# Weighted sums of an attention over 25,088 keys in runs of eight score slots, and the context's low part in the staged block

## The chip, the cores and the metric

One Trainium2 chip, one core of it. The metric is the device time of one execution in microseconds (us). The kernel before takes 2219.5 us (median of three executions, 2218.13 to 2221.45).

## The reference, cut to what matters

One layer works on 256 query tokens of width 512. It has a cross attention over a context of 25,088 rows, a convolution with a scan and a gated feed-forward part, and a routed attention part. Only the cross attention is touched here:

```python
qh = split_heads(q @ w_q.T + b_q)           # 16 heads of 32
kh = split_heads(k @ w_k.T + b_k)           # k = v = ctx, 25,088 rows of 512
vh = split_heads(v @ w_v.T + b_v)
attn = softmax(qh @ kh.T / sqrt(32))
out = (attn @ vh) @ w_o.T + b_o
```

All is float32. To run products on TensorE in its one-pass 32-bit form (`float32r`), each operand of a product is split into a rounded high part and the rest, its low part, and three products (high·high, low·high, high·low) are summed.

## The kernel before

The context comes in 49 blocks (`NB`) of 512 keys (`BLK`). While the attention works on block b, the keys and values of block b+1 are projected, and the context of block b+2 is loaded and split. All engines run hand-written programs in a fixed order, with semaphores between them.

**TensorE.** `attend_block` (L644) runs for one block through four groups g of four heads each. A group has four score slots s, one for each 128 keys. In the order of the code a group is: the scores of two slots (8 matmuls, `scores`, L594), one value projection of the next block (12 matmuls, L564), the scores of the other two slots, one key projection of the next block (12 matmuls, L567), and the weighted sums of the group's four slots (`weighted_sum`, L606; 16 matmuls in plain float32, which the trace records as 32, each on a 32-column strip of the array). In the text S, V, K and W stand for a pair of score slots, a value projection, a key projection and a run of weighted sums; so a group is S V S K W. The last block has no projections: two score slots and two weighted sums take turns (L648).

**ScalarE.** `exp_block` (L930) takes the exponential of each slot (L899) into one of four buffers `probs[:, s % 4]`, which is free again when the weighted sum and the running sum of the slot four before are done (L897, L898). After every fourth slot it makes the high part of a key projection (`key_hi`, L906) and, where there is a block to load, one quarter of the high part of the context of block b+2 (`context_hi`, L928). The first quarter of a block waits for the load of that block to land.

**VectorE.** `sum_block` (L1144) adds each slot's exponentials to a running sum (L1116), adds the bias to the values (L1108), makes the low part of the keys (L1101), and after every fourth slot one quarter of the context's low part (`context_lo`, L1141).

**SyncE's queue.** `move_block` (L380) issues, for block b: the load of block b+2 into `staging[b % 2]` (1 MB, L383), which may start when block b has been split; then two times 12 transfers of 128 KB that stack the key parts of block b+1 in the form that `scores` reads (`stack_keys`, L366). The first twelve wait for two key projections of block b+1, the second twelve for all four. The queue is in program order, so the load for b+2 stands behind the second twelve of the move before.

**GpSimd** splits blocks 0 and 1 at the start (`split`, L451) and waits before block 1 until the sample scores are made (`sampled`, L473), as these read the padded queries `q_pad`, which lie where block 1's parts go.

High and low parts of two blocks lie in `c_sb` (`ctx_split`), 8192 columns; `staging` holds two raw blocks. The tail's weights `wup` are loaded into the place of `c_sb` after the last projections (L395).

Of the kernel before, what the change touches and what calls it, by code (L numbers as in the profile page):

```python
# [40 lines left out]
LOOPS = (NB - 3) // 2  # L41
assert 2 * LOOPS + 3 == NB
STACK = 3 * DH + 1
STACK_DMAS = 3 * HG
# [39 lines left out]
def perceiver_layer(nc, x_d, ctx_d, wq_d, wk_d, wv_d, wo_d, rows_d, small_d, wgate_d, wup_d, wdown_d, wproj_d, oproj_d,  # L84
                    out_d):
    with ExitStack() as es:
# [55 lines left out]
        acc = arena[:, 4096:8192].rearrange("p (h q) -> p h q", h=HEADS)  # L142
        probs = arena[:, 8192:12288].rearrange("p (s h q) -> p s h q", s=4, h=HG)

# [9 lines left out]

        q_pad = c_sb[:, 1].rearrange("p s c n -> p (s c n)").rearrange("p (h q) -> p h q", h=HEADS)
        q_pad_again = stk[:, :, 0:T]
# [184 lines left out]
        def _(sp):  # L341
# [27 lines left out]
            def move(r):  # L369
# [17 lines left out]
                over_blocks(sp, move_block)  # L387
                sp.wait_ge(ctx_lo_done, CT * (r.past + NB))
# [49 lines left out]
        def _(pool):  # L438
# [12 lines left out]
            def split(r, b):  # L451

                pool.wait_ge(ctx_loaded[b[1]], 16 * (b[0] + r.past_loads[b[1]] + 1))
                for c in range(CT):
                    pool.tensor_tensor(c_sb[:, b[1], 0, c], staging[:, b[1], c], ones[:, 0:1].to_broadcast([P, BLK]),
                                       ALU.mult).then_inc(ctx_hi_done, 1)
                for c in range(CT):
                    pool.wait_ge(ctx_hi_done, CT * r.count(b) + c + 1)
                    pool.tensor_tensor(c_sb[:, b[1], 1, c], staging[:, b[1], c], c_sb[:, b[1], 0, c].bitcast(F32),
                                       ALU.subtract).then_inc(ctx_lo_done, 1)  # L460
# [11 lines left out]
            pool.memset(acc, 0.0).then_inc(acc_zeroed, 1)  # L472
            pool.wait_ge(sampled, G)  # L473
            split(first_run, (0, 1))

            with general_path(pool):
# [4 lines left out]
                def round_all(b, first):  # L481
                    pool.wait_ge(all_loaded, 16 * b + 16)
                    if not first:
                        pool.wait_ge(khat_made, G * b)
                    round_to(c_sb[:, 0, 0], staging[:, 1]).then_inc(all_rounded, 1)
                over_all(pool, round_all)
# [47 lines left out]
        def _(pe):  # L534
# [24 lines left out]
            def project(r, b, kind, n, bank):  # L559

                terms = [(w, s, c) for w, s in ((0, 0), (1, 0), (0, 1)) for c in range(CT)]
                for i, (w, s, c) in enumerate(terms):
                    if kind == "V":
                        mm = pe.matmul(ps[:, bank, :], c_sb[:, b[1], s, c, n * P:(n + 1) * P], w_sb[:, 2 + w, c, :],  # L564
                                       start=(i == 0), stop=(i == len(terms) - 1))
                    else:
                        mm = pe.matmul(ps[:, bank, :], w_sb[:, w, c, n * P:(n + 1) * P], c_sb[:, b[1], s, c, :],  # L567
                                       start=(i == 0), stop=(i == len(terms) - 1))
# [30 lines left out]
            def weighted_sum(r, b, s):  # L599
# [5 lines left out]
                for j in range(HG):  # L605
                    mm = pe.matmul(ps[j * DH:(j + 1) * DH, 4 + g // 2, (g % 2) * T:(g % 2 + 1) * T],  # L606
                                   v_sb[:, b[1], kt, (HG * g + j) * DH:(HG * g + j + 1) * DH],
                                   probs[:, s % 4, j, :], start=False, stop=False, skip_group_check=True)
                mm.then_inc(pv_done, 1)
# [30 lines left out]
            def attend(r):  # L640
# [3 lines left out]
                def attend_block(b, first, last, load):  # L644
# [11 lines left out]
                    for g in range(G):  # L656
# [43 lines left out]
            with general_path(pe):  # L700
                def scores_all(b, first):

                    pe.wait_ge(all_rounded, b + 1)
                    for g in range(G):
                        if not (first and g < 2):
                            pe.wait_ge(khat_copied, G * b + g - 1)
                        for c in range(CT):
                            mm = pe.matmul(ps[:, 6 + g % 2, :], w_kh[:, c, g * P:(g + 1) * P], c_sb[:, 0, 0, c, :],
                                           start=(c == 0), stop=(c == CT - 1))
# [166 lines left out]
        def _(act):  # L876
# [16 lines left out]
            def exps(r, b, s, first):  # L893
                n = SLOTS * r.count(b) + s
                act.wait_ge(s_made, n + 1)
                if not (first and s < 4):
                    act.wait_ge(pv_done, n - 3)  # L897
                    act.wait_ge(summed, n - 3)  # L898
                act.activation(probs[:, s % 4], ps[:, 2 * (s % 2):2 * (s % 2) + 2, :], ACT.Exp,  # L899
                               scale=SCALE).then_inc(exp_done, 1)  # L900
# [18 lines left out]
            def attend(r):  # L919
                def context_hi(b, c, first):  # L920

                    if c == 0:
# [3 lines left out]
                        if first:  # L926
                            act.wait_ge(ctx_lo_done, CT * (r.past + 2))
                    act.activation(c_sb[:, b[1], 0, c], staging[:, b[1], c], ACT.Copy).then_inc(ctx_hi_done, 1)  # L928
# [131 lines left out]
        def _(v):  # L1060
# [49 lines left out]
            def sum_exps(r, b, s, first):  # L1110
# [3 lines left out]
                if not (first and s == 0):  # L1114
                    v.wait_ge(summed, n)
                v.tensor_tensor(acc[:, HG * g:HG * (g + 1), :], acc[:, HG * g:HG * (g + 1), :], probs[:, s % 4],  # L1116
                                ALU.add).then_inc(summed, 1)
# [17 lines left out]
            def attend(r):  # L1135
                v.wait_ge(acc_zeroed, r.before + 1)

                def context_lo(b, c):

                    v.wait_ge(ctx_hi_done, CT * (r.count(b) + 2) + c + 1)  # L1140
                    v.tensor_tensor(c_sb[:, b[1], 1, c], staging[:, b[1], c], c_sb[:, b[1], 0, c].bitcast(F32),  # L1141
                                    ALU.subtract).then_inc(ctx_lo_done, 1)

                def sum_block(b, first, last, load):  # L1144
                    for s in range(SLOTS):
# [269 lines left out]
```

## Time and profile before

| | us |
|---|---|
| median of three executions | 2219.5 |
| the profiled execution's own time | 2219.89 |
| its span, first to last instruction | 2218.3 |
| TensorE matmuls busy | 2070.7 (93%) |
| VectorE busy | 1519.5 (68%) |
| ScalarE busy | 1071.1 (48%) |
| GpSimd busy | 135.7 (6%) |
| mean granted TensorE clock | 0.97 of full |

The span is 1.6 us below the execution's own time. The table says which engine is full on average; what a stage waits for is read from the timeline of that stage. The attention's steady part, blocks 1 to 46, is the stretch from 103.94 to 1935.15 us; block 47, which loads nothing more, runs to 1972.99 and block 48 to about 1992.5. The rest is the start and the tail.

### The profile page before, as it was taken

The page shows a single profiled execution, that of the slowest core. Times are in us where ns is not written, and L with a number is a line of the kernel's source. Part 1 is how long each engine was busy: PE and PEld are TensorE (multiplying, and loading weights), DVE is VectorE, ACT ScalarE, POOL GpSimd, SP SyncE. Part 2 cuts the span into 40 slices and gives each one's busy share as a digit, 9 for nine tenths or more (in the row PEclk, how much of TensorE's full clock was granted, in tenths as well). Part 3 has the DMA queues.
Part 4 walks back from the last instruction along what each step waited for, and adds up shares of the span by engine and source line. Part 5 has one row for each costly group of instructions (what it writes and reads, how often), then busy time and mean ns, then how long its engine had stood idle before and what let it go on. Part 6 is the DMA issues. An engine that isn't in the chain of part 4 may idle for free.

```text
span 2218.3 us, 40235 instructions
## 1 busy us (share of the span) xinstructions
PE 2070.7 (93%) x15011; PEld 1582.7 (71%) x15011; DVE 1519.5 (68%) x1548; ACT 1071.1 (48%) x1266; POOL 135.7 (6%) x47
## 2 busy tenths in 40 slices
PE   6999999999999999999999999999999999993977
PEld 5777777777777777777777777777777777761965
DVE  5666676676666776666767667676766767677766
ACT  2444554555554555555555545555554545552540
POOL 5100000000000000000000000000000000003661
PEclk8999999999999999999999999999999999995978
DMA  5444443444334444344433444334433444354120
GB/s 164 110 105 104 117 102 87 120 104 109 105 96 116 104 107 105 93 120 104 104 104 96 121 104 101 104 97 123 104 96 104 102 123 103 94 164 154 77 76 10
DMA packets 111653, 234.74 MB, mean 106 GB/s; under 512 B 20065, under 2 KB 21761, under 8 KB 104321
## 3 DMA queue, kind: packets, MB, share of 16 engines
q1 hardware_dynamic: 111618, 234.29, 40.2%
q8 instruction: 20, 0.33, 0.1%
q14 instruction: 15, 0.12, 0.0%
HBM read 77.95 MB, written 0.54 MB: 35 GB/s over the span
## 4 chain that ended last, share of the span: by engine, by line
PE 57%; SPq 16%; DMA 11%; DVE 7%; ACT 6%; issue 3%; ACTq 0%; DVEq 0%
PE ps L567 19%; SPq L366 15%; PE ps L564 13%; PE ps L594 11%; DMA staging<-in_ctx 10%; PE ps L606 8%; ACT arena L899 4%; DVE k_split L1101 2%; ACT k_split L906 1%; PE ps L782 1%; PE ps L838 1%; DVE arena_r L1281 1%; PE ps L760 1%; DVE ctx_split L1095 1%; DMA arena<-in_wq 1%
## 5 line engine op out<-in xcount | busy, mean ns | idle before, releaser
L1116 DVE TENSOR_TENSOR arena<-arena 128x1024 f32<-128x1024 f32 x784 | 960.4, 1225 | 349.5 <-ACT arena L899 307.9
L899 ACT ACTIVATE arena<-ps 128x1024 f32<-128x1024 f32 x784 | 757.1, 1024 | 460.3 <-PE ps L594 379.8
L567 PE MATMUL ps<-ctx_split,w_split 128*128 128x512 f32 x2352 | 584.4, 398 | 0.0
L564 PE MATMUL ps<-w_split,ctx_split 128*128 128x512 f32 x2352 | 570.2, 391 | 0.0
L594 PEld LDWEIGHTS ps<-q_stack,k_stack 97*128 97x128 f32 x3136 | 412.1, 190 | 178.6 <-ACT arena L899 86.6
L594 PE MATMUL ps<-q_stack,k_stack 97*128 97x256 f32 x3136 | 476.2, 292 | 56.0 <-ACT arena L899 55.2
L567 PEld LDWEIGHTS ps<-ctx_split,w_split 128*128 128x128 f32 x2352 | 439.5, 193 | 84.8
L564 PEld LDWEIGHTS ps<-w_split,ctx_split 128*128 128x128 f32 x2352 | 428.5, 188 | 81.2
L606 PE MATMUL ps<-arena 128*32 128x256 f32 x6272 | 379.9, 382 | 0.0
L606 PEld LDWEIGHTS ps<-arena 128*32 128x32 f32 x6272 | 183.3, 109 | 169.4 <-issue 67.7
L906 ACT ACTIVATE k_split<-ps,small 128x512 fp32r<-128x512 f32 x196 | 135.0, 689 | 297.9 <-PE ps L567 297.9
L1141 DVE TENSOR_TENSOR ctx_split<-staging,ctx_split 128x512 fp32r<-128x512 f32 x188 | 128.6, 684 | 194.9 <-ACT ctx_split L928 194.9
L928 ACT ACTIVATE ctx_split<-staging 128x512 fp32r<-128x512 f32 x188 | 117.0, 623 | 200.5 <-DMA staging<-in_ctx 200.5
L1101 DVE SCALAR_TENSOR_TENSOR k_split<-ps,small,k_split 128x512 fp32r<-128x512 f32 x196 | 146.9, 750 | 60.9 <-ACT k_split L906 60.9
L1108 DVE TENSOR_TENSOR arena<-ps,rows 128x512 f32<-128x512 f32 x196 | 133.9, 683 | 6.8 <-PE ps L564 6.8
L509 POOL MEMSET before<- 128x256 f32 x1 | 0.3, 312 | 1944.9 <-issue 1944.9
L1281 DVE TENSOR_TENSOR arena_r<-arena,arena_r 128x256 fp32r<-128x256 f32 x16 | 36.4, 2277 | 7.7 <-ACT arena_r L1014 7.7
L760 PE MATMUL ps<-staging_r,arena_r 128*128 128x512 f32 x64 | 23.8, 415 | 6.1 <-DVE arena_r L1281 6.1
L498 POOL TENSOR_TENSOR wup_r<-wup,arena_r 128x2048 fp32r<-128x2048 f32 (+1 forms) x5 | 27.8, 5559 | 4.3 <-ACT arena_r L962 4.3
L838 PE MATMUL ps<-arena_r 128*128 128x512 f32 x64 | 19.6, 451 | 7.0 <-DVE wdown L1348 7.0
L782 PE MATMUL ps<-early_r,gate_hi 128*128 128x256 f32 x128 | 21.6, 293 | 4.1 <-ACT early_r L1001 4.0
L782 PEld LDWEIGHTS ps<-early_r,gate_hi 128*128 128x128 f32 x128 | 19.2, 199 | 5.6 <-ACT early_r L1001 4.3
(203 smaller groups left out, 624.5 us busy)
## 6 DMA issues: line engine op xcount, KB each, us to landing
k_stack<-k_split SPq DMA_DIRECT2D x1176, 128.0 KB, 2.4
staging<-in_ctx SPq DMA_DIRECT2D x49, 1024.0 KB, 4.8
wup<-in_wup SPq DMA_DIRECT2D x1, 4096.0 KB, 16.1
wgate<-in_wgate SPq DMA_DIRECT2D x1, 4096.0 KB, 14.2
wdown<-in_wdown SPq DMA_DIRECT2D x1, 4096.0 KB, 24.6
wup<-in_wproj SPq DMA_DIRECT2D x2, 2048.0 KB, 10.3
wgate<-in_wproj SPq DMA_DIRECT2D x1, 2048.0 KB, 8.0
oproj<-in_oproj SPq DMA_DIRECT2D x1, 2048.0 KB, 13.4
```

What stands on the lines that cost most here:

```text
L366: sp.dma_start(stk[part * DH:(part + 1) * DH, HG * groups.start + j:HG * groups.stop:HG, :].bitcast(F32), k_sb[j * DH:(j + 1) * DH, half, ...
L564: mm = pe.matmul(ps[:, bank, :], c_sb[:, b[1], s, c, n * P:(n + 1) * P], w_sb[:, 2 + w, c, :], start=(i == 0), stop=(i == len(terms) - 1))
L567: mm = pe.matmul(ps[:, bank, :], w_sb[:, w, c, n * P:(n + 1) * P], c_sb[:, b[1], s, c, :], start=(i == 0), stop=(i == len(terms) - 1))
L594: mm = pe.matmul(ps[:, 2 * (s % 2) + j // 2, (j % 2) * T:(j % 2 + 1) * T], stk[0:STACK, HG * g + j, kt * P:(kt + 1) * P], q_stk[0:STACK, H ...
L606: mm = pe.matmul(ps[j * DH:(j + 1) * DH, 4 + g // 2, (g % 2) * T:(g % 2 + 1) * T], v_sb[:, b[1], kt, (HG * g + j) * DH:(HG * g + j + 1) * DH],
L899: act.activation(probs[:, s % 4], ps[:, 2 * (s % 2):2 * (s % 2) + 2, :], ACT.Exp, scale=SCALE).then_inc(exp_done, 1)
L906: act.activation(k_sb[:, 0, g, :], ps[:, bank, :], ACT.Identity, bias=par("b_k")[:, g:g + 1]).then_inc(kh_done, 1)
L928: act.activation(c_sb[:, b[1], 0, c], staging[:, b[1], c], ACT.Copy).then_inc(ctx_hi_done, 1)
L1101: v.scalar_tensor_tensor(k_sb[:, 1, g, :], ps[:, bank, :], par("b_k")[:, g:g + 1], k_sb[:, 0, g, :].bitcast(F32), ALU.add, ALU.subtract).t ...
L1108: v.tensor_tensor(v_sb[:, b[1], kt, :], ps[:, bank, :], rows[:, 0, :], ALU.add).then_inc(v_done, 1)
L1116: v.tensor_tensor(acc[:, HG * g:HG * (g + 1), :], acc[:, HG * g:HG * (g + 1), :], probs[:, s % 4], ALU.add).then_inc(summed, 1)
L1141: v.tensor_tensor(c_sb[:, b[1], 1, c], staging[:, b[1], c], c_sb[:, b[1], 0, c].bitcast(F32), ALU.subtract).then_inc(ctx_lo_done, 1)
```

## The change

Weighted sums no longer follow every group but every second one, for eight slots at a time; there are eight exponential buffers, four in the old place and four in a new tile `probs_high`. Room for it comes from the context: only the high parts keep a tile of their own (`c_hi`), the low part is written over the raw block in `staging`. A block's place in `staging` is therefore free only when its key and value projections are done, and the load of the block two further is issued then, ahead of the second twelve stack transfers. The quarters of the context split come after slots 7, 9, 11 and 13 instead of 3, 7, 11 and 15. The padded queries move to another place, so GpSimd no longer waits before it splits block 1. The tail's `wup` lies over the key parts now, and its load waits until the last stack transfers have landed.

```diff
+RING = 8
+SPLIT_AFTER = [7, 9, 11, 13]
...
-            c_sb = sb(main, "ctx_split", [P, 2, 2, CT, BLK], F32R)
+            c_hi = sb(main, "ctx_high", [P, 2, CT, BLK], F32R)
             k_sb = sb(main, "k_split", [P, 2, G, BLK], F32R)
+            probs_high = sb(main, "probs_high", [P, KT, HG, T], F32)
...
+        def probs(s):
+            return (probs_low if s % RING < KT else probs_high)[:, s % KT]
+        def context(b, half):
+            return (c_hi, staging_r)[half][:, b[1]]
...
+                def load_over(b):
+                    sp.wait_ge(k_made, G * (r.count(b) + 1))
+                    sp.wait_ge(v_made, KT * (r.count(b) + 1))
+                    sp.dma_start(staging[:, b[1]], ctx_rows(after(b, 2))).then_inc(ctx_loaded[b[1]], 16)
+
-                def move_block(b, first, last, load):
+                def move_block(b, load):
+                    stack_keys(r, after(b), 0)
                     if load:
-                        sp.wait_ge(ctx_lo_done, CT * (r.count(b) + 1))
-                        sp.dma_start(staging[:, b[1]], ctx_rows(after(b, 2))).then_inc(ctx_loaded[b[1]], 16)
-                    if not last:
-                        for two in range(G // 2):
-                            stack_keys(r, after(b), two)
+                        load_over(after(b))
+                    stack_keys(r, after(b), 1)
+                load_over((0, 0))
+                move_block((0, 0), True)
...
-            sp.wait_ge(k_made, G * NB)
-            sp.wait_ge(v_made, KT * NB)
+            for two in range(G // 2):
+                sp.wait_ge(stacked[two], 16 * STACK_DMAS * NB)
             sp.dma_start(wup[:, :, :], wup_d.rearrange("(c p) n -> p c n", p=P)).then_inc(tail_loaded["wup"], 16)
...
-            pool.wait_ge(sampled, G)
             split(first_run, (0, 1))
...
                         project(r, nxt, "K", g, 7)
-                        for s in steps:
-                            weighted_sum(r, b, s)
+                        if g % 2 == 1:
+                            for s in range(KT * (g - 1), KT * (g + 1)):
+                                weighted_sum(r, b, s)
...
-                if not (first and s < 4):
-                    act.wait_ge(pv_done, n - 3)
-                    act.wait_ge(summed, n - 3)
+                if not (first and s < RING):
+                    act.wait_ge(pv_done, n - RING + 1)
+                    act.wait_ge(summed, n - RING + 1)
...
-                        if s % KT == KT - 1 and load:
-                            context_hi(b, s // KT, first)
+                        if s in SPLIT_AFTER and load:
+                            context_hi(b, SPLIT_AFTER.index(s), first)
...
-                        if s % KT == KT - 1 and load:
-                            context_lo(b, s // KT)
+                        if s in SPLIT_AFTER and load:
+                            context_lo(b, SPLIT_AFTER.index(s))
```

## Rows read from the trace of the kernel before

**Rows 1.** Windows: stretch, length, busy time (instructions) of PE, PEld, DVE, ACT, POOL; clock.

```profile
103.94:1935.15 1831.21, 1776.82 (x13252) 1346.94 (x13248) 1257.29 (x1289) 933.33 (x1104) 0.00 (x0) 0.99 0.42 105
1935.15:1972.99 37.84, 37.84 (x292) 29.11 (x288) 25.32 (x25) 18.31 (x20) 0.00 (x0) 1.00 0.37 84
```

**Rows 2.** Timeline (start, length, engine, line), one group of block 47.

```profile
1944.61 1.21 PE L594 MATMUL ps<-q_stack,k_stack 97*128 97x256 f32 x8
...
1945.66 2.91 PE L564 MATMUL ps<-w_split,ctx_split 128*128 128x512 f32 x12
...
1948.41 1.12 PE L594 MATMUL ps<-q_stack,k_stack 97*128 97x256 f32 x8
...
1949.09 1.95 ACT L899 ACTIVATE arena<-ps 128x1024 f32<-128x1024 f32 x2 [1.76 <-PE ps L594]
...
1949.37 2.91 PE L567 MATMUL ps<-ctx_split,w_split 128*128 128x512 f32 x12
...
1952.21 1.93 PE L606 MATMUL ps<-arena 128*32 128x256 f32 x32
...
1954.07 1.21 PE L594 MATMUL ps<-q_stack,k_stack 97*128 97x256 f32 x8
```

**Rows 3.** Timeline, second group of a block in the steady part.

```profile
1029.12 0.33 SPq L383 DMA_DIRECT2D staging<-in_ctx  x1
1029.22 0.69 ACT L906 ACTIVATE k_split<-ps,small 128x512 fp32r<-128x512 f32 x1 [1.23 <-PE ps L567]
...
1031.95 2.91 PE L564 MATMUL ps<-w_split,ctx_split 128*128 128x512 f32 x12
1033.84 0.63 ACT L928 ACTIVATE ctx_split<-staging 128x512 fp32r<-128x512 f32 x1 [3.93 <-DMA staging<-in_ctx]
1034.38 3.78 ACT L899 ACTIVATE arena<-ps 128x1024 f32<-128x1024 f32 x4
...
1035.43 0.74 PE L594 MATMUL ps<-q_stack,k_stack 97*128 97x256 f32 x4 [0.58 <-ACT arena L899]
```

**Rows 4.** Groups by line, blocks 1 to 46: busy, mean ns; idle before and releaser.

```profile
L1116 DVE TENSOR_TENSOR arena<-arena 128x1024 f32<-128x1024 f32 x736 | 901.6, 1225 | 326.6 <-ACT arena L899 288.3
...
L594 PE MATMUL ps<-q_stack,k_stack 97*128 97x256 f32 x2944 | 446.8, 292 | 54.4 <-ACT arena L899 54.4
...
L1101 DVE SCALAR_TENSOR_TENSOR k_split<-ps,small,k_split 128x512 fp32r<-128x512 f32 x184 | 137.9, 750 | 52.4 <-ACT k_split L906 52.4
...
L1141 DVE TENSOR_TENSOR ctx_split<-staging,ctx_split 128x512 fp32r<-128x512 f32 x185 | 126.6, 684 | 194.9 <-ACT ctx_split L928 194.9
```

**Rows 5.** Timeline, last block: weighted sums of two slots and what follows.

```profile
1983.84 1.07 PE L606 MATMUL ps<-arena 128*32 128x256 f32 x16
...
1984.84 1.37 PE L594 MATMUL ps<-q_stack,k_stack 97*128 97x256 f32 x8
```

**Rows 6.** Timeline, SyncE's queue and TensorE where a block begins.

```profile
1021.18 7.64 SPq L366 DMA_DIRECT2D k_stack<-k_split  x12
...
1021.44 1.21 PE L594 MATMUL ps<-q_stack,k_stack 97*128 97x256 f32 x8
```

**Rows 7.** One line's instructions, L366: issue in ns (min/median/max), time to landing.

```profile
L366 SPq DMA_DIRECT2D k_stack<-k_split x1176: 585/597/1415, 50.1 to 1980.2; - x196
...
DMA to landing us min/median/max: 2.3/2.4/3.4
```

**Rows 8.** Timeline, start: the split of block 1 and its first reader.

```profile
60.30 5.01 POOL L459 TENSOR_TENSOR ctx_split<-staging,ctx_split 128x512 fp32r<-128x512 f32 x4
...
67.15 2.91 PE L564 MATMUL ps<-w_split,ctx_split 128*128 128x512 f32 x12
```

**Rows 9.** Timeline, end of the attention and start of the tail.

```profile
1981.54 0.50 SPq L395 DMA_DIRECT2D wup<-in_wup  x1
...
1982.72 1.18 PE L594 MATMUL ps<-q_stack,k_stack 97*128 97x256 f32 x8 [0.78 <-DMA k_stack<-k_split]
...
2013.37 1.91 ACT L962 ACTIVATE arena_r<-wup 128x2048 fp32r<-128x2048 f32 x1 [21.37 <-issue]
```

More of the change, by code:

```diff
@@ L378, in move @@
                 stack_keys(r, (0, 0), 1)
-                def move_block(b, first, last, load):
-                    if load:
-                        sp.wait_ge(ctx_lo_done, CT * (r.count(b) + 1))
-                        sp.dma_start(staging[:, b[1]], ctx_rows(after(b, 2))).then_inc(ctx_loaded[b[1]], 16)
-                    if not last:
-                        for two in range(G // 2):
-                            stack_keys(r, after(b), two)
-                over_blocks(sp, move_block)
-                sp.wait_ge(ctx_lo_done, CT * (r.past + NB))
+                def load_over(b):
[4 more added lines that the diff above has]
+                    stack_keys(r, after(b), 0)
+                    if load:
+                        load_over(after(b))
+                    stack_keys(r, after(b), 1)
+                load_over((0, 0))
+                move_block((0, 0), True)
+                with sp.Fori(0, LOOPS - 1) as i:
+                    move_block((i, 1), True)
+                    move_block((i + 1, 0), True)
+                move_block((LOOPS - 1, 1), True)
+                move_block((LOOPS, 0), False)
+                move_block((LOOPS, 1), False)
+                sp.wait_ge(k_made, G * (r.past + NB))
+                sp.wait_ge(v_made, KT * (r.past + NB))
                 sp.dma_start(wo_sb, wo_d.rearrange("(c p) n -> p c n", p=P)).then_inc(tail_loaded["wo"], 16)
             move(first_run)
-            sp.wait_ge(k_made, G * NB)
-            sp.wait_ge(v_made, KT * NB)
+            for two in range(G // 2):
+                sp.wait_ge(stacked[two], 16 * STACK_DMAS * NB)
             sp.dma_start(wup[:, :, :], wup_d.rearrange("(c p) n -> p c n", p=P)).then_inc(tail_loaded["wup"], 16)
@@ L454, in split @@
                 for c in range(CT):
-                    pool.tensor_tensor(c_sb[:, b[1], 0, c], staging[:, b[1], c], ones[:, 0:1].to_broadcast([P, BLK]),
+                    pool.tensor_tensor(context(b, 0)[:, c], staging[:, b[1], c], ones[:, 0:1].to_broadcast([P, BLK]),
                                        ALU.mult).then_inc(ctx_hi_done, 1)
@@ L458, in split @@
                     pool.wait_ge(ctx_hi_done, CT * r.count(b) + c + 1)
-                    pool.tensor_tensor(c_sb[:, b[1], 1, c], staging[:, b[1], c], c_sb[:, b[1], 0, c].bitcast(F32),
+                    pool.tensor_tensor(context(b, 1)[:, c], staging[:, b[1], c], context(b, 0)[:, c].bitcast(F32),
                                        ALU.subtract).then_inc(ctx_lo_done, 1)
@@ L484, in round_all @@
                         pool.wait_ge(khat_made, G * b)
-                    round_to(c_sb[:, 0, 0], staging[:, 1]).then_inc(all_rounded, 1)
+                    round_to(c_hi[:, 0], staging[:, 1]).then_inc(all_rounded, 1)
                 over_all(pool, round_all)
@@ L563, in project @@
                     if kind == "V":
-                        mm = pe.matmul(ps[:, bank, :], c_sb[:, b[1], s, c, n * P:(n + 1) * P], w_sb[:, 2 + w, c, :],
+                        mm = pe.matmul(ps[:, bank, :], context(b, s)[:, c, n * P:(n + 1) * P], w_sb[:, 2 + w, c, :],
                                        start=(i == 0), stop=(i == len(terms) - 1))
                     else:
-                        mm = pe.matmul(ps[:, bank, :], w_sb[:, w, c, n * P:(n + 1) * P], c_sb[:, b[1], s, c, :],
+                        mm = pe.matmul(ps[:, bank, :], w_sb[:, w, c, n * P:(n + 1) * P], context(b, s)[:, c, :],
                                        start=(i == 0), stop=(i == len(terms) - 1))
@@ L607, in weighted_sum @@
                                    v_sb[:, b[1], kt, (HG * g + j) * DH:(HG * g + j + 1) * DH],
-                                   probs[:, s % 4, j, :], start=False, stop=False, skip_group_check=True)
+                                   probs(s)[:, j, :], start=False, stop=False, skip_group_check=True)
                 mm.then_inc(pv_done, 1)
@@ L927, in context_hi @@
                             act.wait_ge(ctx_lo_done, CT * (r.past + 2))
-                    act.activation(c_sb[:, b[1], 0, c], staging[:, b[1], c], ACT.Copy).then_inc(ctx_hi_done, 1)
+                    act.activation(context(b, 0)[:, c], staging[:, b[1], c], ACT.Copy).then_inc(ctx_hi_done, 1)
                 def exp_block(b, first, last, load):
@@ L1140, in context_lo @@
                     v.wait_ge(ctx_hi_done, CT * (r.count(b) + 2) + c + 1)
-                    v.tensor_tensor(c_sb[:, b[1], 1, c], staging[:, b[1], c], c_sb[:, b[1], 0, c].bitcast(F32),
+                    v.tensor_tensor(context(b, 1)[:, c], staging[:, b[1], c], context(b, 0)[:, c].bitcast(F32),
                                     ALU.subtract).then_inc(ctx_lo_done, 1)
```

10 lines of the change are left out of this document (5 added, 5 removed).

## The prediction

> **What bounds the kernel now.** I cut the span with the windows view at the starts of blocks. Blocks 1 to 46 take 1831.21 us, 39.81 each; block 47, which has the same matmuls and splits no context, takes 37.84 with TensorE busy all the time at full clock [rows 1]. So TensorE is the bound, and each of the 46 blocks loses 1.97 us to something that has to do with loading: 90.6 us in all. TensorE's busy time in the 46 blocks is 1776.82, or 38.63 a block [rows 1]; the loss is thus 54.4 us of idle TensorE (1831.21 - 1776.82) and 36.2 us of matmuls that take longer than in block 47 (46 x 37.84 = 1740.64). The idle part is one row of the groups by line: scores that wait for exponentials [rows 4].
>
> The timeline shows why the exponentials are late [rows 3]. SyncE issues the load at 1029.12, ScalarE makes a key's high part at 1029.22 and then stands until the load has landed, 1033.84, 4.7 us after its issue; only behind that quarter of the context come the next exponentials, at 1034.38. TensorE's value projection, begun at 1031.95, is over 2.75 us later, at 1034.70; its next scores are released at 1035.43. The load is late because it is issued behind twelve stack transfers, which take 7.64 us of the queue from 1021.18 on, at the beginning of the block [rows 6]. The slower matmuls go with that stall: the mean granted clock is 0.99 in the 46 blocks and 1.00 in block 47 [rows 1]; the clock alone would explain about 1% of 1777 us, some 18 of the 36 us, and the rest are matmuls stretched while they alternate with single exponentials.
>
> Inside a clean group the starts on TensorE give the price of each step [rows 2]: S 1.05 (1944.61 to 1945.66), V 2.75, S 0.96, K 2.84, W 1.86, sum 9.46; four of them are the 37.84.
>
> **The change part by part.**
>
> *Weighted sums in eights.* They leave the matmuls as they are and halve the runs: two per block instead of four. What does a run cost beyond its matmuls? In the last block a run of two slots lasts 1.00 us from its start to the next start (1983.84 to 1984.84) [rows 5], a run of four 1.86 [rows 2]. Two more slots are worth 0.86, so a run has 0.14 of its own. Around it the score pair behind a run takes 1.05 against 0.96, and the projection ahead of it 2.84 against 2.75 [rows 2], 0.09 each. One run less saves 0.14 + 0.09 + 0.09 = 0.32 us, a block 0.64. The new block should take 37.84 - 0.64 = 37.20 us if nothing waits. No row shows eight slots in a run or a K followed by scores. Bounds: nothing saved (the fixed costs scale with the matmuls), or twice as much, 0.64 a run; I take 0.32, from start-to-start times.
>
> *Do the exponentials keep up without the pause of a run?* Count from the end of a K that no run follows. Scores of the next two slots need exponentials of the two slots before: these began 0.68 us after their scores did (1948.41 to 1949.09) and take 1.95 the pair [rows 2], over 1.1 us before that K ends. ScalarE then makes the key's high part (0.1 + 0.69) and, in the third group, a context quarter (0.63) [rows 3], so the next pair of exponentials ends by 1.42 + 1.95 = 3.4; the scores that need the first of them start at 0.96 + 2.75 = 3.71, the second 0.48 later. First slack: 1.3 us (3.71 - 2.4), second 0.8. VectorE makes the low key part by about 1.6 (0.85 + 0.75) [rows 4]; the next K needs it at 4.67. Exponential buffers: slot 8 needs slot 0's weighted sum, which stands ahead of slot 8's scores on TensorE. VectorE's total is 25.32 in a clean block [rows 1] plus four quarters of 0.684 [rows 4], 28.1 of 37.2; ScalarE's 18.31 + 4 x 0.63 = 20.8. I cost this at nothing; if the slack of 0.8 were not there, say 0.5 us per block came back, it would be 23 us.
>
> *Load earlier in the block's time, split later.* The load now waits for the last K of the block before, and stands ahead of the second twelve stack transfers. That K ends 1.86 before the next block's first scores, at 1021.44 - 1.86 = 1019.58 [rows 2, 6], so the load is issued 9.5 us earlier than now. Its first reader is after slot 7, not slot 3. From K's end to the end of the second K of the next block there are W 3.58 (1.86 + 2 x 0.86) and two groups without a run, 1.05 + 2.75 + 0.96 + 2.75 + 0.96 + 2.75 + 0.96 + 2.84 = 15.02: 18.6 us for a load that takes 4.7 [rows 3]. The stall should go, all 1.97 us, as without it the clock and the matmuls should be those of block 47.
>
> *The stack transfers behind the load.* Now they start 1.6 us after K's end (1021.18), the twelfth is issued by 1028.2 and lands 2.4 later [rows 6, 7], 11.0 after K's end. Their reader, slot 8, comes 3.58 + 15.02 + 3.58 = 22.2 after K's end. There are 11 us of slack against at most the load's own 4.7. What is late next: nothing on these queues.
>
> *In place.* The low part has the same shape, engine and 0.684 us [rows 4]; cost none. SyncE's new waits on the last projections have only the second twelve stacks behind them, just costed.
>
> *Start.* GpSimd finishes block 1's split at 65.31; its reader runs at 67.15 [rows 8], behind scores that it did not hold up. The earlier split gains nothing.
>
> *Tail.* `wup` waits for the last stack transfers, about 1 us more than its 1981.54; its first reader is at 2013.37 and waits for something else [rows 9]. 4 MB at the load's pace are 4 x 4.7 = 19 us, so 11 us of cover remain. In the last block scores wait 0.78 us for stack transfers [rows 9]; the longer run ahead of that block (1.72 us more) takes the wait away: -0.8.
>
> **The sum**, against the profiled execution's own 2219.89: 46 x (39.81 - 37.20) = 120.0; blocks 0 and 47 lose their runs only, 2 x 0.64 = 1.3; last block 0.8. 2219.89 - 122.1 = 2097.8. The median is 0.4 lower than that execution, so 2097.4; I say 2097.5.
>
> **The rivals.**
>
> *Only the stall goes (A).* A run of eight costs twice a run of four. Against: two and four slots differ by 0.86, not 0.93. Time: 2219.5 - 90.6 - 0.8 = 2128.
>
> *The stall stays in another form (B).* Something else holds the exponentials once a block, for instance the slack of 0.8 us after slots 11 and 13 proves short and the clock keeps falling; only the runs are saved. For: the split still sits between exponentials on ScalarE. Against: 18.6 us for the load. Time: 2219.5 - 48 x 0.64 = 2189.
>
> *Slower (C): the stacks land after slot 8 wants them.* Place: the first scores of the third group. If each stack transfer, sharing the engines with the load, took the largest issue time of the trace, 1.415 us [rows 7], the twelve would take 17.0; behind the load's 4.7, with 1.6 ahead and 3.4 to land, the last would be there at 26.7, 4.5 us late, in each of 46 blocks: 2097.5 + 207 = 2304. The change loses from the point where the stacks land 22.2 + 2.6 = 24.8 us after K's end (120/46 = 2.6). Against: 1415 ns stands alone beside a median of 597. The Trainium skill's page "DMA: Bandwidth & Descriptors" (section "Queues, rings and completion order") says that each engine takes the descriptors of a ring in order, which speaks against putting a long load ahead of short transfers in one queue. By that rule the first stacks wait for what is left of the load, 4.7 - 1.6 = 3.1 us, and with the queue's own pace kept the last lands at 14.1 of 22.2: the sum would be the same.
>
> *It doesn't do what it says (D).* The load is issued late in another way (SyncE stands at a wait that is ahead of it, the first twelve stacks) and the wait moves to slot 7 with its old size, while the runs gain nothing: 2219.5. Against: the first twelve are due at mid-block and done some 10 us before the last K.
>
> **How the numbers follow.** Forecast 0.76, with its own range 2084 (half as much again per run, 16 us, less what the start or clock gives) to 2121 (the 23 us above); A 0.10 at 2128, B 0.07 at 2189, C 0.03, D 0.04. The range 2084 to 2132 takes in the forecast's bounds and A and leaves out B, C and D and a little at the forecast's edges, about 0.18. A measurement tells 0.2%, 4.4 us, from no change. Faster: 0.76 + 0.10 + 0.07 = 0.93; same: D, 0.04; slower: C, 0.03.
>
> **What would show it.** Steps right: the stretch of 46 blocks takes about 1711 us; no row in which scores wait for exponentials for more than a few us in all; ScalarE's context quarter never waits for the load; W rows of 64 records lasting 3.5 to 3.6 us; clock 1.00 there. Wrong: idle TensorE ahead of the scores after slots 11 or 13 (B), scores released by stack transfers in mid-block (C), a run of eight at 3.7 us or more with 0.09 still ahead of each projection (A).

## The result and the profile after

The changed kernel takes 2098.7 us (median of four executions, 2097.2 to 2099.9) against 2219.2 before; the ratio is 0.9455, 95% interval 0.9439 to 0.9472. Forecast were 2097.5 us. The profiled execution took 2097.9 us with a span of 2096.2, 122.1 us shorter than before.

The windows view of the changed kernel, cut at the same events as before: first scores of block 0, blocks 1 to 46, end of the weighted sums, end of the kernel. The columns are those of [rows 1].

```profile
0.00:66.63 66.63, 43.88 (x182) 36.00 (x182) 34.65 (x32) 11.97 (x15) 41.97 (x27) 0.90 0.52 158
66.63:104.13 37.50, 37.50 (x290) 29.56 (x289) 28.74 (x33) 21.43 (x25) 0.00 (x0) 1.00 0.42 117
104.13:1815.33 1711.20, 1711.20 (x13253) 1356.77 (x13249) 1250.47 (x1288) 927.05 (x1104) 0.00 (x0) 1.00 0.47 112
1815.33:1852.53 37.20, 37.20 (x293) 29.49 (x289) 25.02 (x24) 18.09 (x20) 0.00 (x0) 1.00 0.37 86
1852.53:1871.23 18.70, 17.88 (x196) 11.76 (x196) 15.62 (x13) 15.45 (x16) 0.00 (x0) 1.00 0.91 300
1871.23:2096.20 224.97, 154.19 (x818) 128.30 (x810) 160.31 (x160) 70.28 (x86) 95.49 (x20) 0.82 0.22 83
```

Blocks 1 to 46 take 1711.20 us where they took 1831.21 [rows 1]: 37.20 a block, and TensorE is busy for all of it at full clock. A block that loads now takes exactly as long as block 47, which doesn't. The differences of all stretches add up: start +0.83, block 0 -0.64, blocks 1 to 46 -120.01, block 47 -0.64, last block -0.81, tail -0.83; together -122.1. The last two are read once more below, as where they are cut matters.

Half a block on TensorE (timeline, start and length), between two runs of weighted sums, with one pair of exponentials:

```profile
1015.53 1.21 PE L617 MATMUL ps<-q_stack,k_stack 97*128 97x256 f32 x8
1016.58 2.00 PE L587 MATMUL ps<-w_split,ctx_high 128*128 128x512 f32 x8
1018.42 1.07 PE L587 MATMUL ps<-w_split,staging_r 128*128 128x512 f32 x4
1019.33 1.12 PE L617 MATMUL ps<-q_stack,k_stack 97*128 97x256 f32 x8
1020.28 2.00 PE L590 MATMUL ps<-ctx_high,w_split 128*128 128x512 f32 x8
1022.13 1.07 PE L590 MATMUL ps<-staging_r,w_split 128*128 128x512 f32 x4
1023.03 1.12 PE L617 MATMUL ps<-q_stack,k_stack 97*128 97x256 f32 x8
...
1024.34 1.93 ACT L923 ACTIVATE probs_high<-ps 128x1024 f32<-128x1024 f32 x2
...
1026.74 1.12 PE L617 MATMUL ps<-q_stack,k_stack 97*128 97x256 f32 x8
...
1030.54 1.93 PE L629 MATMUL ps<-arena 128*32 128x256 f32 x32
1032.29 1.91 PE L629 MATMUL ps<-probs_high,arena 128*32 128x256 f32 x32
1034.13 1.21 PE L617 MATMUL ps<-q_stack,k_stack 97*128 97x256 f32 x8
```

From the first scores behind one run to the first scores behind the next (1015.53 to 1034.13) is 18.60 us. A projection shows as two rows now, as its last four matmuls read the low part from the staged block; 1016.58 to 1019.33 is 2.75 as before [rows 2]. The scores behind a key projection start without a gap (1023.03, 2.75 after 1020.28). The run of eight lasts from 1030.54 to 1034.13, 3.59 us, against 1.86 for four [rows 2].

The groups by line of blocks 1 to 46 say what is left of the wait for exponentials, 54.4 us in [rows 4]:

```profile
L617 PE MATMUL ps<-q_stack,k_stack 97*128 97x256 f32 x2945 | 421.7, 286 | 0.0
```

SyncE's queue (timeline) at the run that starts at 1030.54: the load is issued 0.27 us after the last key projection, the second twelve stack transfers from 1.5 us behind the load on.

```profile
1030.81 0.34 SPq L395 DMA_DIRECT2D staging<-in_ctx  x1
...
1032.30 7.65 SPq L377 DMA_DIRECT2D k_stack<-k_split  x12
```

What that costs the transfers is read from the same line's times to landing: first these twelve, then the next block's first twelve, which have no load ahead of them (issue, first and last start; then the time to landing).

```profile
L377 SPq DMA_DIRECT2D k_stack<-k_split x12: 588/597/606, 1032.3 to 1039.4; - x12
DMA to landing us min/median/max: 4.5/4.7/4.8
...
L377 SPq DMA_DIRECT2D k_stack<-k_split x12: 585/597/606, 1050.7 to 1057.8; - x12
DMA to landing us min/median/max: 2.3/2.4/2.5
```

### The profile page after: what moved, and what is told of

Its sections match the earlier page's. It is cut to its first block, busy times and chain, and to the rows that moved or that the text cites. A ratio compares the mean times of both kernels' runs of the same rounds, so it can differ in the third digit from the quotient of the medians.

```text
span 2096.2 us, 40450 instructions
## 1 busy us (share of the span) xinstructions
PE 2001.8 (96%) x15011; PEld 1591.9 (76%) x15011; DVE 1514.8 (72%) x1548; ACT 1064.3 (51%) x1266; POOL 137.5 (7%) x47
## 4 chain that ended last, share of the span: by engine, by line
PE 92%; DVE 6%; issue 1%; DMA 1%; ACT 0%; SPq 0%; DVEq 0%; ACTq 0%
PE ps L587 26%; PE ps L590 26%; PE ps L617 19%; PE ps L629 17%; PE ps L806 1%; PE ps L862 1%; DVE arena_r L1305 1%; PE ps L784 1%; DMA arena<-in_wq 1%; PE ps L894 1%; PE ps L578 0%; DVE route L1353 0%; DVE route L1354 0%; DVE early L1269 0%; DVE early_r L1119 0%
## 5 line engine op out<-in xcount | busy, mean ns | idle before, releaser
L1140 DVE TENSOR_TENSOR arena<-arena 128x1024 f32<-128x1024 f32 x392 | 480.5, 1226 | 388.3 <-ACT arena L923 367.6
L923 ACT ACTIVATE arena<-ps 128x1024 f32<-128x1024 f32 x392 | 381.0, 1025 | 468.2 <-PE ps L617 387.3
L1140 DVE TENSOR_TENSOR arena<-arena,probs_high 128x1024 f32<-128x1024 f32 x392 | 480.2, 1225 | 56.8 <-ACT probs_high L923 31.9
L923 ACT ACTIVATE probs_high<-ps 128x1024 f32<-128x1024 f32 x392 | 379.9, 1024 | 114.9 <-DVE arena L1140 78.9
L590 PE MATMUL ps<-ctx_high,w_split 128*128 128x512 f32 x1568 | 394.6, 394 | 0.6 <-DVE k_split L1125 0.6
L587 PE MATMUL ps<-w_split,ctx_high 128*128 128x512 f32 x1568 | 392.8, 392 | 0.0
L590 PEld LDWEIGHTS ps<-ctx_high,w_split 128*128 128x128 f32 x1568 | 283.2, 190 | 51.6 <-DVE k_split L1125 0.8
L587 PEld LDWEIGHTS ps<-w_split,ctx_high 128*128 128x128 f32 x1568 | 281.7, 189 | 50.7
L590 PE MATMUL ps<-staging_r,w_split 128*128 128x512 f32 x784 | 209.7, 389 | 0.0
L587 PE MATMUL ps<-w_split,staging_r 128*128 128x512 f32 x784 | 209.6, 389 | 0.0
```

What stands on the lines that cost most here:

```text
L587: mm = pe.matmul(ps[:, bank, :], context(b, s)[:, c, n * P:(n + 1) * P], w_sb[:, 2 + w, c, :], start=(i == 0), stop=(i == len(terms) - 1))
L923: act.activation(probs(s), ps[:, 2 * (s % 2):2 * (s % 2) + 2, :], ACT.Exp, scale=SCALE).then_inc(exp_done, 1)
```

## The experiments

### What a run of weighted sums costs

Two kernels change only the length of the runs in the changed kernel. Runs of four again:

```diff
-                        if g % 2 == 1:
-                            for s in range(KT * (g - 1), KT * (g + 1)):
-                                weighted_sum(r, b, s)
+                        for s in steps:
+                            weighted_sum(r, b, s)
```

> The changed kernel, but with its weighted sums after every group again, in runs of four slots; eight buffers, the load and the split as changed. Theory (a run has a fixed price of 0.32 us beside its matmuls): two runs more in each of 48 blocks, 48 x 0.64 = 31 us, so 2098.7 + 31 = 2129, a block 37.84. Rival (all of the gain is the stall at the load, runs are free): 2099. Rival (a run's price is twice that, the sum of both gaps seen on the weight loads): 2160.

Measured: 2129.9 us (2128.4 to 2130.7), 31.2 more than with runs of eight. No scores wait in the steady part, where a block takes 37.84 us, 0.32 more for each of its two extra runs. Runs of two:

```diff
+                        for s in steps[:2]:
+                            weighted_sum(r, b, s)
                         pe.wait_ge(kl_done, G * r.count(nxt) + g)
                         project(r, nxt, "K", g, 7)
-                        if g % 2 == 1:
-                            for s in range(KT * (g - 1), KT * (g + 1)):
-                                weighted_sum(r, b, s)
+                        for s in steps[2:]:
+                            weighted_sum(r, b, s)
```

> The changed kernel with its weighted sums in runs of two slots, one ahead of each key projection and one behind it: eight runs a block instead of two. Theory (fixed price of 0.32 us a run, whatever its length and neighbours): six runs more, 48 x 6 x 0.32 = 92 us, 2191. Rival (the price belongs to the change from a key projection to a run, and is smaller where scores stand ahead of the run): half of the new runs at 0.23, 2178. Rival (runs are free): 2099.

Measured: 2195.3 us (2193.3 to 2196.7), 96.6 more than with runs of eight, for six runs more in each of 48 blocks: 0.335 us a run, and the same from the length of a steady block, 39.2 against 37.2. The timeline of this kernel on TensorE shows where it lies:

```profile
1001.42 1.12 PE L617 MATMUL ps<-q_stack,k_stack 97*128 97x256 f32 x8
1002.47 1.07 PE L629 MATMUL ps<-probs_high,arena 128*32 128x256 f32 x16
1003.47 2.11 PE L590 MATMUL ps<-ctx_high,w_split 128*128 128x512 f32 x8
...
1006.41 1.07 PE L629 MATMUL ps<-probs_high,arena 128*32 128x256 f32 x16
1007.41 1.22 PE L617 MATMUL ps<-q_stack,k_stack 97*128 97x256 f32 x8
```

The scores ahead of a run take 1.05 us (1001.42 to 1002.47) instead of 0.96, the run 1.00, and the key projection between two runs 2.94 (1003.47 to 1006.41) instead of 2.75: 0.09 on the way into a run and 0.09 to 0.10 on the way out, whichever neighbour it has, and 0.14 in the run. So the price is one of the run, not of its length, and the rivals "free" and "twice" fall. Of the 122 us the longer runs bring 31.

### What takes the stall away

Two kernels change the kernel before, each in one place. First only the places of the context quarters:

```diff
+SPLIT_AFTER = [7, 9, 11, 13]
...
-                        if s % KT == KT - 1 and load:
-                            context_hi(b, s // KT, first)
+                        if s in SPLIT_AFTER and load:
+                            context_hi(b, SPLIT_AFTER.index(s), first)
...
-                        if s % KT == KT - 1 and load:
-                            context_lo(b, s // KT)
+                        if s in SPLIT_AFTER and load:
+                            context_lo(b, SPLIT_AFTER.index(s))
```

> The kernel before with one edit: the quarters of the context split come after slots 7, 9, 11 and 13. Load, buffers and runs as before. Theory (the stall is the first quarter on ScalarE's queue ahead of a load that lands 14.3 us after the last key projection, while after slot 7 it is wanted some 19 us after it): the 46 x 1.97 = 91 us go, 2219.2 - 90.6 = 2129. Rival (four buffers make the later quarters late in turn, or the new place of the load in the queue was needed): 2219.

Measured: 2128.4 us (2127.1 to 2129.1), ratio to the kernel before 0.9585 (0.9569 to 0.9601). The groups by line of ScalarE show the quarters with no idle time ahead of them:

```profile
L929 ACT ACTIVATE ctx_split<-staging 128x512 fp32r<-128x512 f32 x188 | 117.6, 626 | 0.0
```

Then only the place of the load in SyncE's queue:

```diff
...
-                def move_block(b, first, last, load):
-                    if load:
-                        sp.wait_ge(ctx_lo_done, CT * (r.count(b) + 1))
-                        sp.dma_start(staging[:, b[1]], ctx_rows(after(b, 2))).then_inc(ctx_loaded[b[1]], 16)
-                    if not last:
-                        for two in range(G // 2):
-                            stack_keys(r, after(b), two)
+                def load_split(b):
+                    sp.wait_ge(ctx_lo_done, CT * (r.count(b) + 1))
+                    sp.dma_start(staging[:, b[1]], ctx_rows(after(b, 2))).then_inc(ctx_loaded[b[1]], 16)
+                def move_block(b, load):
+                    stack_keys(r, after(b), 0)
+                    if load:
+                        load_split(after(b))
+                    stack_keys(r, after(b), 1)
...
```

> The kernel before with one edit: the load is issued ahead of the second twelve stack transfers of a block instead of behind them (its place in the staging buffer is free by then). The quarters stay after slots 3, 7, 11 and 15. Theory (the load's landing against its first reader): it lands long before slot 3, the stall goes, 2129. Rival (the quarter of the context between exponentials is itself what holds TensorE, wherever the load is): 2219.

Measured: 2127.9 us (2126.5 to 2129.4), ratio 0.9582 (0.9566 to 0.9598). Either edit alone takes the whole stall away, some 92 us, in the kernel before, without eight buffers and without the low part in the staged block. Neither was a move of a few us: the first quarter is wanted one group later, 9.46 us, and the load is issued 11.0 us ahead of the second twelve (1037.99 against 1048.97 in this kernel's timeline) instead of 7.9 us after the second twelve begin [rows 3, 6].

The same two things undone in the changed kernel. Both at once:

```diff
-SPLIT_AFTER = [7, 9, 11, 13]
+SPLIT_AFTER = [3, 7, 11, 15]
...
-                    stack_keys(r, after(b), 0)
-                    if load:
-                        load_over(after(b))
-                    stack_keys(r, after(b), 1)
+                    for two in range(G // 2):
+                        stack_keys(r, after(b), two)
+                    if load:
+                        load_over(after(b))
```

> The changed kernel with the load put back behind the second twelve stack transfers and the quarters of the split back after slots 3, 7, 11 and 15; runs of eight and the place of the low part as changed. Theory (load's landing against its first reader): the load lands 14.3 us after the last key projection, exponentials go on at 14.9, the scores that need them are released 1.05 us late and their second half about 0.5 more, 1.6 us of idle TensorE a block, with slower matmuls behind it (0.67 for each idle us in the kernel before) up to 2.6: 2172 to 2218. Rival (the longer runs cover it): 2099.

Measured: 2206.0 us (2202.4 to 2214.1), 107 more than the changed kernel; the stall is back. Who waited for whom, of TensorE and of ScalarE in this kernel (total, times, longest):

```profile
PE ps L617 <- ACT probs_high L923: 63.3, 92, 2.2
...
ACT ctx_high L952 <- DMA staging<-in_ctx: 114.7, 46, 3.5
```

It is the pair of waits of [rows 3] again, 46 times. TensorE idles 1.38 us a block (63.3 / 46, expected 1.6). The profiled execution is the slowest of the four (2214.1 us), so the price is read inside it: blocks 1 to 46 take 1825.22 us, 114.0 more than in the changed kernel, 63.3 of it idle and 50.7 in slower matmuls, 0.80 us for each idle us. Then only the first line of that diff, with the load left early:

> The changed kernel with only the quarters of the split back after slots 3, 7, 11 and 15. Theory: the load, issued at the end of the last key projection, has landed 5.6 us later, and slot 3's quarter is wanted 11 us after it: no wait, 2099. Rival (the later places of the quarters are needed as well): a wait of about 1 us a block comes back, 2145 or more.

Measured: 2098.0 us (2096.7 to 2098.5): as the changed kernel. The four combinations of early or late load and early or late split thus leave one that costs time, late load with early split, and that was the kernel before. (Late load with late split ran only in the kernel before, early load with late split only as the changed kernel, the other two in both.)

### How much slack the stack transfers have behind the load

Rival C was priced from the slack of these transfers, so the slack was measured, by holding the second twelve back until a known matmul of the next block. In both kernels `stack_keys` takes the place of its wait from a flag; the last block's transfers are not held:

```diff
...
-                sp.wait_ge(kl_done, G * r.count(b) + groups.stop)
+                if hold:
+                    sp.wait_ge(k_made, G * (r.count(b) + 1) + 1)
+                else:
+                    sp.wait_ge(kl_done, G * r.count(b) + groups.stop)
...
```

> The changed kernel, with the second twelve stack transfers of a block held until the first key projection of the next block is made, 11.1 us after the last key projection instead of 1.6. Theory (their reader, slot 8, comes 22.2 us after it; twelve take 7.0 to the last issue and 2.4 to land): the last lands at 20.6, no change, 2099. Rival (the slack is mostly used up by the load ahead of them): each us of delay shows, up to 46 x 9.4 us, 2531.

Measured: 2098.6 us (2098.1 to 2099.3), no change with the transfers some 9.5 us later. The hold also takes them away from the load: in the steady part of both held kernels the load lands in 4.8 us (median) instead of 5.6, and the transfers in 2.4. With `sp.wait_ge(v_made, KT * (r.count(b) + 1) + 2)` in the place of the `k_made` line:

> As the one held for the first key projection, but held until the second value projection of the next block is made, 14.8 us after the last key projection. Theory: the last transfer lands at 24.3, 2.1 us after slot 8 wants it, in 47 blocks: 2099 + 100 = 2200 with the matmuls at their pace, up to 2266 if they are slower behind the idle time as in the kernel before (0.67 us for each idle us). Rival (the slack is larger than worked out): 2099.

Measured: 2292.3 us (2290.2 to 2294.3), slower than the kernel before (ratio 1.0331, 1.0314 to 1.0349), and above the upper end of what was expected. TensorE's waits in this kernel, then its timeline around one of them:

```profile
PE ps L620 <- DMA k_stack<-k_split: 111.7, 47, 3.7
```

```profile
1032.48 1.91 PE L632 MATMUL ps<-probs_high,arena 128*32 128x256 f32 x32
1036.65 2.05 PE L620 MATMUL ps<-q_stack,k_stack 97*128 97x256 f32 x8 [2.25 <-DMA k_stack<-k_split]
1038.49 2.70 PE L590 MATMUL ps<-w_split,ctx_high 128*128 128x512 f32 x8
1041.03 1.09 PE L590 MATMUL ps<-w_split,staging_r 128*128 128x512 f32 x4
```

And its windows behind the wait:

```profile
1036.60:1041.00 4.40, 4.35 (x16) 3.91 (x17) 1.96 (x2) 2.46 (x3) 0.00 (x0) 0.62 0.89 203
1041.00:1050.00 9.00, 9.00 (x51) 7.82 (x50) 7.47 (x9) 5.50 (x7) 0.00 (x0) 1.00 0.31 71
```

The wait is near what was worked out, 2.25 us here and 111.7 / 47 = 2.4 in the mean (expected 2.1): the reader does come some 22 us after the last key projection, and transfers that no load delays have a slack of 11 us. The granted clock is 0.62 in the 4.4 us behind the wait, a mix of the two levels 1.2 and 2.4 GHz, and 1.00 after that; eight score matmuls take 1.84 us (1036.65 to 1038.49) instead of 1.05. From the first scores of block 0 to those of the last block this kernel takes 1980.6 us and the changed one 1785.9: 194.7 more, 111.7 of waiting and 83 of slower matmuls, 0.74 us for each us of waiting, where the kernel before had 0.67 (36.2 / 54.4). So both terms of the upper end were short: the wait by 11.7 us in all, which at 1.67 is some 20 of the 26 us that were missed, and the price of the slower matmuls.

### The start

The changed kernel's first scores come 0.83 us later than before, where no cost was forecast. GpSimd's wait for the sample scores put back:

```diff
             pool.memset(acc, 0.0).then_inc(acc_zeroed, 1)
+            pool.wait_ge(sampled, G)
             split(first_run, (0, 1))
```

> The changed kernel with GpSimd's wait for the sample scores put back ahead of the split of block 1. The first scores of block 0 start at 66.63 us in the changed kernel and at 65.80 in the kernel before. Theory (the earlier split runs beside VectorE's subtraction of the queries' low part and its last copies, which take longer for it): first scores at 65.8, the subtraction back from 1.95 to 1.23 us; the time 0.8 us less, below what can be told. Rival (the new place of the padded queries costs it): 66.6, and the subtraction at 1.95.

Measured: 2097.2 us (two executions), not to be told from 2098.7; but the timeline of the start tells it. Changed kernel:

```profile
26.33 14.96 DVE L1119 CAST early_r<-arena 32x1024 fp32r<-32x1024 f32 x4
...
27.94 7.36 POOL L492 MEMSET k_stack<- 1x8192 f32 x1
...
39.27 5.90 POOL L479 TENSOR_TENSOR ctx_high<-staging,ones 128x512 fp32r<-128x512 f32 x4
41.32 1.95 DVE L1121 TENSOR_TENSOR arena<-arena 128x1024 fp32r<-128x1024 f32 x1
```

With the wait:

```profile
40.69 1.23 DVE L1122 TENSOR_TENSOR arena<-arena 128x1024 fp32r<-128x1024 f32 x1
...
65.59 1.51 PE L618 MATMUL ps<-q_stack,k_stack 97*128 97x256 f32 x8
```

The subtraction is back from 1.95 to 1.23 us and the first scores start at 65.59, as expected: the earlier split cost 0.8 to 1.0 us, as it runs beside VectorE's subtraction (of the 1.04 between the two first scores 0.28 is there before the copies begin, 26.33 against 26.05). The Trainium skill names this, in "GPSIMD Engine Reference", section "8. Key points": GpSimd shares its SBUF interfaces with VectorE and contends with instructions of VectorE that have two inputs in SBUF. The subtraction has two, and the trace agrees, with 1.95 against 1.23.

The changed kernel's fence shows more: the four copies of the padded queries last 14.96 us while GpSimd sets memory beside them, a row of ones and then the running sums to zero. The second and third copy by themselves, each with the GpSimd instruction that was running when it began:

```profile
27.94 7.36 POOL L492 MEMSET k_stack<- 1x8192 f32 x1
28.45 7.39 DVE L1119 CAST early_r<-arena 32x1024 fp32r<-32x1024 f32 x1
...
35.36 3.94 POOL L496 MEMSET arena<- 128x4096 f32 x1
35.88 3.97 DVE L1119 CAST early_r<-arena 32x1024 fp32r<-32x1024 f32 x1
```

Each copy ends 0.54 to 0.55 us after that instruction does (35.84 after 35.30, 39.85 after 39.30): it waits for the whole of it, 7.36 us or 3.94. Hence the last kernel, one line ahead of the two memsets:

```diff
             pool.wait_ge(wv_lo_done, 1)
+            pool.wait_ge(q_padded, HG)
 
             pool.memset(stk[3 * DH:STACK, :, :].bitcast(F32), 1.0).then_inc(ones_row_set, 1)
```

> The changed kernel, with GpSimd's two zeroings (the stack's row of ones, the running sums) held until VectorE has made the four copies of the padded queries, which take 15.0 us in the changed kernel while GpSimd zeroes beside them. Theory (the zeroings slow the copies): the copies take some 5 us instead of 15, TensorE's sample scores start some 10 us earlier, and as the stretch behind them is a chain of TensorE, VectorE and transfers the first scores of block 0 come 6 to 10 us earlier: 2089 to 2093. Rival (the copies are slow by themselves): GpSimd is later for nothing, 2099 or, where the split of block 1 becomes late, up to 2105.

Measured: 2086.5 us (2085.3 to 2088.4), ratio to the kernel before 0.9404 (0.9390 to 0.9418); the best time of all, 12.2 us under the changed kernel. Its timeline:

```profile
26.61 4.31 DVE L1120 CAST early_r<-arena 32x1024 fp32r<-32x1024 f32 x4
...
30.95 1.22 DVE L1122 TENSOR_TENSOR arena<-arena 128x1024 fp32r<-128x1024 f32 x1
...
31.04 6.94 POOL L493 MEMSET k_stack<- 1x8192 f32 x1 [2.82 <-DVE early_r L1120]
...
53.68 1.51 PE L618 MATMUL ps<-q_stack,k_stack 97*128 97x256 f32 x8
```

The copies take 4.31 us (the last three, with nothing on GpSimd, 0.68 to 0.69 each) and end 10.4 us earlier (30.92 against 41.29); the first scores come 12.95 earlier, 53.68 against 66.63. Expected were 6 to 10 us. Of the 2.6 us that the copies don't account for, the subtraction gives 0.7 (1.22 instead of 1.95, as the split is later here too), and the next product 1.7: its first eight matmuls take 2.11 us where they took 3.78 in the changed kernel, soon after 10.9 us of idle TensorE. The granted clock is 0.90 in the first 66.63 us of the changed kernel (above) and 1.00 in this kernel's first 53.67.

## Why the prediction was right, and the steps that missed

*The bound and the stall.* Blocks 1 to 46 were forecast at 1711 us and took 1711.20. That the 1.97 us a block belong to a load that lands after its reader asks is shown from four sides (late split, early load, both undone, one undone). The prediction put the 36.2 us of slower matmuls half to the clock and half to matmuls stretched at the stall. The trace of the kernel before has both, in other sizes. Two of the 46 stretches with a stall, each from one run of weighted sums to the next (9.46 us where nothing waits; columns as in [rows 1]):

```profile
1029.04:1039.76 10.72, 9.97 (x74) 7.24 (x73) 6.25 (x7) 5.00 (x6) 0.00 (x0) 1.00 0.35 118
1305.41:1318.49 13.08, 11.57 (x73) 8.41 (x72) 7.49 (x8) 5.00 (x6) 0.00 (x0) 0.87 0.28 96
```

Busy time above 9.46 is 0.5 us in the first, at full clock, and so it is in 38 of the 46; in eight, as in the second, the clock is 0.87 and it is 2.1 (1.8 once). So 0.5 us for each stall, 23.7 in all, go without the clock, and some 12.5 with it.

*Runs of eight.* 0.32 us a run was forecast from starts in the kernel before [rows 2, 5]; runs of four against eight give 31.2 us for 96 runs, 0.325, and runs of two 0.335. The bounds "nothing" and "twice" were wide.

*Load and split.* The prediction let both go together and gave them one price. Right in the sum, but either would have done; the early load leaves the later split nothing to win, and the other way round. The load lands in 5.6 us (median) beside the stack transfers, not in 4.7 as taken from [rows 3] (4.8 where the transfers are held back); 18.6 us of cover hide that.

*Exponentials without the pause of a run.* The slack worked out after the third group was 1.3 and 0.8 us; in the changed kernel the exponentials behind the quarter end at 1026.27 (1024.34 + 1.93) and the second slot's scores come at 1027.22 (1026.74 + 0.48), 0.95 us. No wait in 46 blocks.

*Stack transfers.* Forecast were 11 us of slack, against at most 4.7 for the load. Where nothing of the load is left the 11 are right: 9.5 us of delay cost nothing, and 13.2 us (14.8 instead of 1.6) give a wait of 2.4. In the changed kernel the load takes part of it: in each of the 46 blocks with a load ahead all twelve land 4.0 to 5.0 us after their issue, not the 2.4 of [rows 7], and the first twelve, with no load ahead, in 2.3 to 2.6; the line's median over both is 2.5. In the block shown the last one lands 13.6 us after the end of the key projection (1039.4 + 4.7 against 1030.54), 8.6 ahead of its reader at 1052.73. The rule of descriptors in ring order, cited from the Trainium skill's "DMA: Bandwidth & Descriptors", section "Queues, rings and completion order", gave 3.1 us of delay and a last landing at 14.1; the trace agrees in direction, with 1.6 to 2.6 us and 13.6.

*Rival C* had the right place and the right point for the wait to begin, but its point of loss was too late: it counted waiting alone, 2.6 us a block, while a us of waiting costs 1.74 in the held kernel. By that the loss begins at about 1.5 us of waiting (2.6 / 1.74, an estimate); with 2.4 the kernel is already slower than before.

*Start.* This step failed: "the earlier split gains nothing" left out that it could cost; it cost 0.8 to 1.0 us.

*Last block and tail.* This step failed too, behind a number that came out. The scores' wait for stack transfers did go, and TensorE ends its weighted sums 0.81 us earlier. But the last block hangs on VectorE's 16 running sums (21.17 us in both kernels), and TensorE now waits the 0.81 longer for the last of them. Before, then after:

```profile
1996.05 0.64 PE L677 MATMUL ps<-arena,ones 128*32 128x256 f32 x8 [2.07 <-DVE arena L1116]
1998.27 9.80 PE L684 MATMUL ps<-staging,early 128*128 128x512 f32 x16 [1.58 <-DVE early L1161]
...
1875.59 0.64 PE L701 MATMUL ps<-arena,ones 128*32 128x256 f32 x8 [2.88 <-DVE arena L1140]
1877.81 8.74 PE L708 MATMUL ps<-staging,early 128*128 128x512 f32 x16 [1.58 <-DVE early L1185]
```

From the first scores of the last block to the output projection of the attention it is 25.28 us in both kernels (1972.99 to 1998.27, 1852.53 to 1877.81): the forecast 0.8 was not gained. What was gained, and not forecast, lies behind: 1.64 us, of which the output projection has 1.06 (8.74 instead of 9.80), with nothing changed there. The granted clock is 0.81 over that product and was 0.72; why it is higher was not tested, nor where the other 0.6 come from.

These misses cancel: -0.8 forecast, and +0.83, 0 and -1.64 measured. The closeness of the whole, 1 us of 2098, is luck to that extent; the 121.3 us of blocks 0 to 47 are not.

## What to carry to other kernels

A stall at a load is a matter of two times, when the load is issued and when the first instruction that needs it stands at the head of its engine; here moving either one was enough (by 9 us and more, for a stand of 3.9), and a small edit in one place gave some 92 of the 122 us that the rebuilt buffer plan gave. Price a group of matmuls of another shape from starts, in runs of two lengths: the difference is the matmuls, the rest is the fixed price, and that price is what a longer run saves. Count an idle us of TensorE as more than one, as the matmuls behind it are slower too. A saving ahead of a wait is none where another engine ends last: look for what else the next step needs.

## What was not expected of the hardware

Two memsets of GpSimd, one of a single partition's row (1 x 8192, 7.36 us), beside VectorE's copies of 32 partitions made the four copies last 14.96 us; without them they took 4.31. A copy that takes 0.69 us alone was held until the GpSimd instruction running at its start had ended.

Waits of TensorE of 1.2 to 2.4 us a block brought 0.67 to 0.80 us of slower matmuls for each us of waiting, in three kernels (before, late load with early split, held transfers). That mean hides two cases: where the granted clock stayed at 1.00 a stall cost 0.5 us beside the wait (38 of 46 stalls before, 29 of 46 with late load and early split), and where it fell the stall cost 1.5 to 3.1, as in each of the 44 stalls of the held kernel that the trace shows apart.

A transfer of 128 KB behind a load of 1 MB in one queue landed in 4.0 to 5.0 us instead of 2.4, all twelve of a row and not the first alone, and the load itself in 5.6 instead of 4.8.
